# One sampling run per row pair, one product over two PSUM banks, and a new order of TensorE's pieces

### What does this kernel compute?

```python
x = x + conv0(gn(x))      # each image has its own 3x3 kernels, sigmoid(...) * weight, from pooled means
x = x + deform(gn(x))     # x is (32, 64, 56, 56) float32

# deform
om = conv3x3(x, w_off) + b_off                 # 27 maps per image
dy, dx, m = om[:, :9], om[:, 9:18], sigmoid(om[:, 18:])
py, px = dy + row + ky, dx + column + kx       # 9 taps
sampled = bilinear(x, py, px) * m
y = einsum('nckhw,ock->nohw', sampled, w) + b
y = relu(batch_norm(y) * gamma + beta)
```

### What was edited?

A sampling run now does all nine taps of a row pair, where it did five taps and then, one slot later, four. The four PSUM banks that took it, one per image and turn, are now two tiles of two banks. VectorE multiplies both images of a row pair in one operation. The offset convolution's nine taps stand in one slot instead of three, the first convolution's nine taps in two slots instead of three. Spreads, projections, small products, square roots and one small VectorE step (`KERNELS_AT`) stand in other slots. The arithmetic is the same. The diff is cut to its core; what is left out renames bank views and halves the counts of the waits on `v_pe` and `prod_v`.

```diff
-SPREAD_AT = {1: 0, 2: 1, 3: 2, 4: 3, 7: 4}
-DIST_AT = {1: 0, 2: 1, 3: 2, 4: 3, 7: 4}
-ROW_DIST_AT, ROW_TENT_AT, OFFSETS_AT, OFFSET_HIGH_AT, TURN_AT = 2, 1, 4, 7, 6
+SPREAD_AT = {0: 0, 1: 1, 2: 2, 4: 3, 5: 4}
+DIST_AT = {1: 0, 2: 1, 3: 2, 4: 3, 5: 4}
+ROW_DIST_AT, ROW_TENT_AT, OFFSETS_AT, OFFSET_HIGH_AT, TURN_AT = 2, 1, 4, 5, 6
 Z_OUT_AT = (1, 4)
 RESIDUAL_AT = (0, 0, 1, 0, 0, 0, 0)
 NORM1_AT, A_HIGH_AT = 3, (4, 7)
 NORM2_AT, B_HIGH_AT = 0, (3, 6)
-SIGMOID_AT = (3, 4)
+SIGMOID_AT = (2, 4)
 GATE_AT, SPLIT_AT = 0, 3
-SMALL_AT = (2, 4)
-KERNELS_AT = 2
-SCALE_AT = 4
-OFF_TAPS = ((), (), (0, 3), (1, 4, 6, 2), (5, 7, 8), (), (), ())
+SMALL_AT = (1, 3)
+ROOT_AT = 4
+KERNELS_AT = 4
+SCALE_AT = 5
+OFF_TAPS = (0, 3, 1, 4, 6, 2, 5, 7, 8)
+OFF_AT = 2
 EARLY_CONV_TAPS = ((0,), (3,), (1,), (4, 6), (2,), (5,), (7,), (8,))
-CONV_TAPS = ((), (), (), (), (), (0, 3, 1), (4,), (6, 2, 5, 7, 8))
-Z_AT = (1, 3)
+CONV_TAPS = ((), (), (), (), (0, 3, 1, 4), (), (6, 2, 5, 7, 8), ())
+Z_AT = (0, 2)
...
-        Vs = [bank(f"Vs{i}") for i in range(4)]
+        Vs = [ctx.enter_context(nc.psum_tensor(f"Vs{i}", [128, 2, 512], F32)) for i in range(2)]
...
-            def sample(q, b, rp, half):
+            def sample(q, b, rp):
                 g = BANDS * q + b
-                n = 2 * (RPS * g + rp)
-                if rp + half == 0:
+                n = RPS * g + rp
+                if rp == 0:
                     pe.wait_ge(s["xw_a"], len(TAP_PAIRS) * (g + 1))
                     pe.wait_ge(s["z_a"], ZGROUPS * q + z_need(b))
-                if n + half == 0:
+                if n == 0:
                     pe.wait_ge(s["sig_a"], 12)
                     pe.wait_ge(s["zeroed"], 4)
-                if n + half == 2:
+                if n == 1:
                     pe.wait_ge(s["res_v"], 2 * BANDS)
-                if half == 0 and n >= 4:
-                    pe.wait_ge(s["prod_v"], n - 2)
-                for k in range(*HALVES[half]):
+                if n >= 2:
+                    pe.wait_ge(s["prod_v"], n - 1)
+                for k in range(TAPS):
                     row = BAND * b + 2 * rp + tap(k)[0] - 2 + ZPAD
                     for i in range(2):
                         for blk in range(2):
                             at = 64 * i + 32 * blk
-                            dst = Vs[(n + i) % 4][64 * blk:64 * blk + PXB, 0:TAPS * SPAN * OWN]
+                            dst = Vs[n % 2][64 * blk:64 * blk + PXB, i, 0:TAPS * SPAN * OWN]
                             last = mm(dst.rearrange("p (o k r) -> p o k r", o=OWN, k=TAPS)[:, :, k, :],
                                       xw[at:at + BC, g % 2, k, PXB * rp:PXB * rp + PXB],
                                       z[at:at + BC, k, :, row:row + SPAN], start=True, stop=True)
-                        if k == TAPS - 1:
-                            last.then_inc(s["v_pe"], 1)
+                last.then_inc(s["v_pe"], 1)
...
-                    if g1 is not None and h in SPREAD_AT:
-                        spread(g1, SPREAD_AT[h])
-                    if is_pair(q):
-                        sample(q, b, h // 2, h % 2)
-                    if g1 is not None:
-                        if h in Z_AT:
-                            for j in z_groups(g1)[Z_AT.index(h):Z_AT.index(h) + 1]:
-                                project(g1 // BANDS, j)
-                    if g2 is not None:
-                        for k in OFF_TAPS[h]:
+                    if h % 2 == 0 and is_pair(q):
+                        sample(q, b, h // 2)
+                    if h == OFF_AT and g2 is not None:
+                        for k in OFF_TAPS:
                             offset_tap(g2, k)
-
+                    if h == TURN_AT and g2 is not None:
+                        turn_offsets(g2)
                     if b == 0 and is_pair(q + 1) and h in SMALL_AT:
                         (gn2_mean if h == SMALL_AT[0] else gn2_var)(q + 1)
                     if b == 2 and is_pair(q + 3) and h in SMALL_AT:
@@ -626,11 +621,15 @@
                         (hidden if h == SMALL_AT[0] else kernels)(q + 3)
                     if b in (4, 5) and is_pair(q + 3) and h in SMALL_AT:
                         dyn_weights(q + 3, 2 * (b - 4) + SMALL_AT.index(h))
+                    if g1 is not None:
+                        if h in SPREAD_AT:
+                            spread(g1, SPREAD_AT[h])
+                        if h in Z_AT:
+                            for j in z_groups(g1)[Z_AT.index(h):Z_AT.index(h) + 1]:
+                                project(g1 // BANDS, j)
                     if is_pair(q + 2):
                         for k in (CONV_TAPS if q >= 0 else EARLY_CONV_TAPS)[h]:
                             conv_tap(q + 2, b, k)
-                    if h == TURN_AT and g2 is not None:
-                        turn_offsets(g2)
                     if b == 1 and h == 6 and is_pair(q - 1):
...
-                    if h == 3:
+                    if h == ROOT_AT:
...
-            def weigh(q, b, rp, i):
+            def weigh(q, b, rp):
                 g = BANDS * q + b
                 n = RPS * g + rp
-                u = 2 * n + i
-                if i == 0:
-                    if rp == 0:
-                        dve.wait_ge(s["wy_p"], g + 1)
-                    if n >= 2:
-                        dve.wait_ge(s["y_v"], n - 1)
+                if rp == 0:
+                    dve.wait_ge(s["wy_p"], g + 1)
+                if n >= 2:
+                    dve.wait_ge(s["y_v"], n - 1)
                 m = TAPS * SPAN
-                dve.wait_ge(s["v_pe"], u + 1)
-                v.tensor_tensor(prod[:, n % 2, i, :, :], Vs[u % 4][0:PXP, 0:m * OWN].rearrange("p (o m) -> p o m", o=OWN),
-                                wy[:, g % 2, 2 * rp + i, :, :].rearrange("p k r -> p (k r)").unsqueeze(1)
-                                .broadcast_to([PXP, OWN, m]), ALU.mult).then_inc(s["prod_v"], 1)
+                dve.wait_ge(s["v_pe"], n + 1)
+                v.tensor_tensor(prod[:, n % 2, :, :, :],
+                                Vs[n % 2][0:PXP, :, 0:m * OWN].rearrange("p i (o m) -> p i o m", o=OWN),
+                                wy[:, g % 2, 2 * rp:2 * rp + 2, :, :].rearrange("p i k r -> p i (k r)").unsqueeze(2)
+                                .broadcast_to([PXP, 2, OWN, m]), ALU.mult).then_inc(s["prod_v"], 1)
 
             def total(q, b, rp):
                 n = RPS * (BANDS * q + b) + rp
-                dve.wait_ge(s["prod_v"], 2 * n + 2)
+                dve.wait_ge(s["prod_v"], n + 1)
...
-                    if is_pair(q):
-                        weigh(q, b, h // 2, h % 2)
+                    if is_pair(q) and h % 2 == 0:
+                        weigh(q, b, h // 2)
```

More of the change, by code:

```diff
@@ L44 @@
 HC = TAPS * C // 2
-HALVES = ((0, 5), (5, TAPS))
 YCH = 4
@@ L249, in conv_bank @@
         def conv_bank(q, b):
-            return Vs[2] if 0 <= q < 2 and (BANDS * q + b) % 2 else Cv
+            return Vs[1][:, 0, :] if 0 <= q < 2 and (BANDS * q + b) % 2 else Cv
         def norm1_out(q, c):
@@ L257, in gn1_bank @@
         def gn1_bank(q):
-            return Vs[1] if q in (1, 2) else Cv
+            return Vs[0][:, 1, :] if q in (1, 2) else Cv
         def gn2_bank(q):
-            return Vs[1] if q == 0 else Cv
+            return Vs[0][:, 1, :] if q == 0 else Cv
         def z_groups(g):
@@ L673, in _ @@
                                         pixels = slice(GPX * blk + PXB * rp, GPX * blk + PXB * rp + PXB)
-                                        last = mm(Vs[0][64 * blk:64 * blk + PXB, 0:H * OWN]
+                                        last = mm(Vs[0][64 * blk:64 * blk + PXB, 0, 0:H * OWN]
                                                   .rearrange("p (r o) -> p o r", o=OWN),
@@ L770, in projected @@
                 if q:
-                    act.wait_ge(s["v_pe"], 2 * RPS * (BANDS * (q - 1) + min(BANDS - 1, (ZG * j + ZG + 2) // BAND) + 1))
+                    act.wait_ge(s["v_pe"], RPS * (BANDS * (q - 1) + min(BANDS - 1, (ZG * j + ZG + 2) // BAND) + 1))
                 at = ZPAD + ZG * j
@@ L800, in column_tents @@
                 if j == 0 and g >= 2:
-                    act.wait_ge(s["v_pe"], 2 * RPS * (g - 1))
+                    act.wait_ge(s["v_pe"], RPS * (g - 1))
                 f(xw[:, g % 2, first:first + n, :], dist[:, d % 3, 0:n, :], ACT.Relu, scale=-1.0, bias=1.0)\
@@ L892, in _ @@
             v.memset(om[:, GPX:GPX + 8], 0.0)
-            for bank in Vs[:-1]:
-                v.memset(bank[:, :], 0.0)
-            v.memset(Vs[-1][:, :], 0.0).then_inc(s["zeroed"], 1)
+            v.memset(Vs[0][:, :, :], 0.0)
+            v.memset(Vs[1][:, :, :], 0.0).then_inc(s["zeroed"], 1)
             def stats1(q, c):
@@ L1028, in row_tents @@
                 if g >= 2:
-                    dve.wait_ge(s["prod_v"], 2 * RPS * (g - 1))
+                    dve.wait_ge(s["prod_v"], RPS * (g - 1))
                 v.tensor_scalar(wy[:, g % 2, :, :, :].rearrange("p a k r -> p (a k r)"), flat(rel), 1.0, -1.0,
```

(24 more changed lines are left out.)

### What did one profiled run look like?

The page is one execution under the profiler, slowest core; times in us unless marked ns, Lnnn a source line. Parts: engine busy times, 40 slices in busy tenths (PEclk is TensorE's granted clock), DMA queues, the critical chain, the costliest instruction groups (busy, mean ns, idle before and its releaser), DMA issues. The chain is left out here.

```text
span 1778.8 us, 111771 instructions; the slowest of 8 cores (1738.8 to 1778.8 us)
## 1 busy us (share of the span) xinstructions
PE 1587.4 (89%) x50342; PEld 1127.5 (63%) x50342; DVE 1501.1 (84%) x2743; ACT 1306.1 (73%) x2280; POOL 699.3 (39%) x601
## 2 busy tenths in 40 slices
PE   4879999899899999989898999999999999988873
PEld 2447676666666666666666666666666667666653
DVE  5549898889898898988888988899989888888875
ACT  4377687788777887777777777788788778667653
POOL 6263344335433443433443344344434444323310
PEclk9777889999999999999999999999999999999985
DMA  5142232322323232322323223232322322221122
GB/s 161 36 112 83 60 96 65 100 55 81 93 66 94 67 102 61 92 76 69 89 65 99 54 76 95 60 100 63 107 56 78 96 65 73 69 50 57 48 75 91
DMA packets 113401, 139.41 MB, mean 78 GB/s; under 512 B 27345, under 2 KB 101521, under 8 KB 110869
## 3 DMA queue, kind: packets, MB, share of 16 engines
q1 hardware_dynamic: 112917, 132.19, 26.8%
HBM read 30.27 MB, written 44.96 MB: 42 GB/s over the span
## 5 line engine op out<-in xcount | busy, mean ns | idle before, releaser
L586 PE MATMUL Vs<-z,xw 32*56 32x48 f32 x32256 | 648.4, 218 | 68.6 <-issue 55.8
L586 PEld LDWEIGHTS Vs<-z,xw 32*56 32x56 f32 x32256 | 528.5, 131 | 269.7 <-issue 222.2
L1044 DVE TENSOR_TENSOR prod<-Vs,wy 120x432 f32<-120x432 f32 x896 | 508.1, 598 | 83.2 <-PE Vs L586 81.7
L1053 DVE TENSOR_REDUCE yp<-prod 120x16 f32<-120x864 f32 x448 | 471.0, 1051 | 11.6
L794 ACT ACTIVATE dist<-Db 128x448 f32<-128x448 f32 (+1 forms) x560 | 279.5, 499 | 189.4 <-PE Db L563 186.1
L494 PE MATMUL Cv<-asp,dw 128*64 128x448 f16 x2520 | 356.8, 375 | 16.0 <-DVE xa L974 4.2
L802 ACT ACTIVATE xw<-dist 128x448 f32<-128x448 f32 (+1 forms) x560 | 302.3, 540 | 17.8
L1259 POOL TENSOR_TENSOR bsp<-xn,bsp 64x896 f16<-64x896 f32 x128 | 233.0, 1820 | 203.6 <-ACT bsp L740 203.4
L1277 POOL TENSOR_TENSOR wy<-wy,mask 120x432 f32<-120x432 f32 x112 | 106.3, 949 | 408.1 <-issue 257.3
L1248 POOL TENSOR_TENSOR asp<-xn,asp 64x784 f16<-64x784 f32 x128 | 207.5, 1621 | 133.9 <-ACT asp L734 127.8
L525 PE MATMUL Ob<-bsp,woff 128*32 128x224 f16 x5376 | 231.1, 270 | 29.4 <-issue 27.8
(11 more groups left out here) (134 smaller groups left out, 1611.9 us busy)
## 6 DMA issues: line engine op xcount, KB each, us to landing
bwin<-bsp SPq DMA_DIRECT2D x448, 66.0 KB, 2.3
awin<-asp SPq DMA_DIRECT2D x448, 58.0 KB, 2.1
xa<-in_x SPq DMA_DIRECT2D x16, 1568.0 KB, 8.0
x<-xn SPq DMA_DIRECT2D x64, 392.0 KB, 3.5
offsets<-om SPq DMA_DIRECT2D x112, 112.0 KB
x_own<-xa SPq DMA_DIRECT2D x128, 24.5 KB
xa<-x_own SPq DMA_DIRECT2D x4, 784.0 KB, 9.6
out<-last_mem SPq DMA_DIRECT2D x8, 392.0 KB, 4.0
```

The lines of the kernel that those rows point to most:

```text
L586: last = mm(dst.rearrange("p (o k r) -> p o k r", o=OWN, k=TAPS)[:, :, k, :], xw[at:at + BC, g % 2, k, PXB * rp:PXB * rp + PXB], z[at:at + ...
L1044: v.tensor_tensor(prod[:, n % 2, i, :, :], Vs[u % 4][0:PXP, 0:m * OWN].rearrange("p (o m) -> p o m", o=OWN), wy[:, g % 2, 2 * rp + i, :, : ...
L1053: v.tensor_reduce(yp[:, q % 2, RPS * b + rp, :, :], prod[:, n % 2, :, :, :], AX.X, ALU.add)\
```

### How fast was the old version?

| | |
|---|---|
| median of three runs, slowest core | 1775.76 us |
| profiled execution, its span | 1778.8 us |
| spans of the eight cores in it | 1738.8 to 1778.8 us |
| PE (TensorE) busy | 1587.4 us, 89% |
| PEld (weight loads, overlap PE) busy | 1127.5 us, 63% |
| DVE (VectorE) busy | 1501.1 us, 84% |
| ACT (ScalarE) busy | 1306.1 us, 73% |
| POOL (GpSimd) busy | 699.3 us, 39% |
| granted TensorE clock, mean of the core shown | 0.937 |

### Faster or slower?

Slower: a run takes 14.6% more time than it did.

The changed kernel is slower. It took 2033.31 us (median of four runs, 2030.31 to 2039.87) beside 1778.45 us for the kernel before (four runs): ratio 1.146, 95% interval 1.1427 to 1.1493, or 255 us. The forecast was 1705 us.

The account below looks back on a forecast made before the run. TensorE was taken to bound the kernel; 94 to 125 us of saved restarts, less a third for new waits, left about 70 us of gain, so 1705 us, with 1660 to 1752 us holding it 8 times in 10.

Parts of the forecast that it names:

- TensorE sets the pace: Steady part: TensorE is 89% busy and VectorE waits 60.1 us for it against 5.1 us, so TensorE's savings count.
- The change removes restarts: TensorE's runs: 7 fewer per band at 0.12 to 0.16 us each, 94 to 125 us over 112 bands.
- One product for both images: VectorE's product of 864 takes about 1050 ns against 1196 ns for two, freeing 65 us, not on the path.
- I take off a third: Closer spreads sharing a bank and the convolution's first tap make TensorE wait more; about 70 us of gain remain.
- The strongest way to the other side: ScalarE holds up TensorE at spreads and first taps by over 1.1 us per band, ending near 1790 us; slower: 0.06.
- Removing half a run is free: Sampling and tap runs: where two become one, only the fixed part of 0.12 to 0.16 us was counted, as saved.
- The clock wasn't in the sum: TensorE's granted clock: the prediction names no such term and gives it no size.

Follow-up runs that it names:

- the two waits mended: Changed kernel with square roots back in slot 3 of ScalarE's order and GpSimd's offsets computed between the two images: 1879.98 us, ratio to before 1.0575.
- the small chains spread out: On the 1879.98 us kernel: first small product one slot later and ahead of the offset taps, kernels' VectorE step and second sigmoid in slot 3: 1856.29 us.

### Why was the prediction wrong?

The forecast was 1705 us, in 1660 to 1752; the kernel took 2033.31 us, 255 more than before.

The main cause: the new slots put TensorE's pieces straight behind requests to ScalarE, GpSimd and VectorE whose replies take longer than what lies between, so TensorE stands. Its idle time went from 191.4 to 437.4 us on the profiled core, while its busy time stayed (1587.4 and 1593.4 us). Moving the square roots one slot up in ScalarE's program, and GpSimd's part of the offsets ahead of the second image, changed no instruction and no order of TensorE, and brought 1879.98 us, 153 of the 255 back.

The busy time stayed because two things cancelled in it. Cores 4 to 7 show this best, as their clock records hold no level but 1.2 and 2.4 GHz in both kernels. As their mean the span grew by 267 us: 231 us of idle time, some 138 us of matmuls at the lower clock, less some 101 us of restarts saved (the last two are estimates: TensorE was busy at 1.2 GHz for 96 us before and 420 us after, and 0.79 of each 1.86 us there are the clock's, as the same 72 sampling matmuls took 1.86 us at 1.2 GHz and 1.07 us at 2.4 GHz).

Point by point:

- *TensorE sets the pace.* Right for the kernel before. In the changed kernel it is busy 78% and no engine leads; what it stands for sets the pace. That it was busy 89% was read as if its own work were all that its order had to serve. The order of the kernel before was also what kept it at 89%.
- *The change removes restarts, 0.12 to 0.16 us each, 94 to 125 us.* Right in mechanism and size. Start to start, a run of 32 and one of 40 sampling matmuls took 0.56 and 0.66 us, and one of 72 takes 1.07 us: 0.15 us less. With the merged sampling run and product alone, four restarts fewer per band, TensorE's busy time fell by 56.5 us on the slowest core; as estimated for 2.4 GHz throughout, from cores 4 to 7, it fell by 63 us, 0.14 us for each of 448 restarts, and with all seven per band by 101 us. The Trainium skill, page "TensorEngine Tiling (Array Packing)", section "Key Properties", says that a change of tiling mode drains the engine; the trace agrees in so far as a merged run saves this time between 32-row sampling pieces and 64- or 128-row ones, but no run separates a drain from whatever else lies between two runs.
- *One product for both images takes about 1050 ns, which frees 65 us of VectorE.* It took 1047 ns. But the forecast added up single times, and two products in a row had overlapped: the product's busy time went from 508.1 to 469.2 us, 39 us less. VectorE was busy for 13 us less in all. It was not on the path, so this cost nothing.
- *"Not all arrives ... I take off a third", some 40 us for closer spreads and first taps.* This is the step that failed, the mis-sized term. It was a guess at a share, not a sum over chains. Measured, idle time rose by 246 us. The durations for such a sum were in the trace of the kernel before: the convolution's first tap follows the slot-4 spread at once and needs a root that comes after that spread's distance, 0.54 + 0.58 + 1.28 + 0.26 us of ScalarE. TensorE stood 2.9 us for it in each band 0 and 2, 88 us in the kernel. The chain to the first spread runs through GpSimd, which the forecast didn't name at all: 105.8 us.
- *The strongest way to the other side: ScalarE holds TensorE up by over 1.1 us per band, 1790 us.* Right in kind, too small by far, and one engine of three. The idle time rose by 2.2 us per band.
- *Removing half a run is free.* The forecast saw only the restart in it. The half runs were also cover: with the merge alone TensorE's idle time rose by 95 us for 56.5 us saved, and the kernel took 1813.98 and 1818.85 us, slower than before by some 40.
- *The clock wasn't in the sum.* This term was put at nothing, and is the second that failed. With waits of about 3 us the granted clock fell to 1.2 GHz and 72 sampling matmuls took 1.93 us in place of 1.14. For one and the same list of TensorE instructions, the mean of cores 4 to 7 was busy 1600.0 us in the changed kernel and 1525.0 with the two waits mended: 75 us. The time that the lower clock took, an estimated 138 us more than before, is more than the 101 us that the saved restarts gave. The Trainium skill, page "TensorE: Matmul & The Clock Gate", "Part 1", says that the throttled clock is the default and activity releases it; the order of events here agrees: first the 3.02 us of standing, then the granted clock at 0.50.

What stays open: with both waits mended and the small chains spread out the kernel took 1856.29 us, 81 over before. Some 40 us is what the merge costs in the old order; no run has the new order without the merge, so how much of the 81 is the merge's isn't shown. The largest wait left is that of spreads for ScalarE (107.7 us), and no run removed it. That waits lower the clock rests on kernels that differ in waits and not in TensorE's list: over 22 of their cores the busy time went from 1514 to 1609 us, and less the estimated share of the clock from 1416 to 1425 us. 27 waits of 1.3 us on average, made on purpose in the kernel before, added 14 us of idle time and 10 us of busy time on cores 4 to 7.

### What carries over to other kernels?

In a kernel whose engines run in program order, every piece between a request and the piece that needs its reply is cover. Before merging or moving pieces, list each such chain with the durations of all engines in it, also of the work queued ahead of the reply on each engine, and set it against what TensorE has left in between; a chain that passes through the piece just ahead is waited out in full. Price the merge's gain (here 0.14 to 0.15 us each) against that, and after the change look at waits per stage: one that is mended may only have hidden the next.

### What did the runs show that I had not expected?

TensorE's busy time is not a constant of its program: with one list of instructions it was 1593.4, 1590.2, 1572.7 and 1537.7 us on the slowest cores of four kernels, by what other engines' orders did to the clock. The granted clocks were 0.877, 0.874, 0.896 and 0.915.

Short VectorE operations can be stretched by GpSimd. In the changed kernel:

```profile
1102.42 1.12 DVE L988 SCALAR_TENSOR_TENSOR ev<-dev,mv 128x1 f32<-128x1 f32 x1
```
```profile
1100.20 3.31 POOL L1245 TENSOR_TENSOR asp<-xn,asp 64x784 f16<-64x784 f32 x2
```

One element per partition took 1.12 us and ended at 1103.54, 0.03 us after GpSimd's two operations did (1103.51). VectorE's `omx`, 277 ns at the median in both kernels, took up to 1858 ns before and 1934 ns after. All of its executions that took over 500 ns, 19 of 112 before and 25 of 112 after, ended 131 to 136 ns behind the end of a GpSimd operation. Its mean was 396 ns between 400 and 1600 us before, and 622 ns between 400 and 1800 us after. The Trainium skill, page "SBUF — State Buffer", says under "SBUF: two separate sides" that the port pair that VectorE and GpSimd share is an exclusive lock and not a split of bandwidth; the ends that coincide agree with that. In the whole kernel `omx` was busy 64.4 us in place of 43.6. With the product's 39 us less, this is most of why VectorE's busy time fell by 13 us only.
